# A scan stage with a recurrence beside it: another order of VectorE's instructions in each step

### What is the reference?

```python
# selective scan, over 256 positions of 8 sequences, 512 channels x 16 states
A_bar = 1.0 + A[None] * dt_t[..., None]
h = A_bar * h + B_t[:, None, :] * dt_t[..., None] * x_t[..., None]
y_t = jnp.sum(C_t[:, None, :] * h, axis=-1)
...
# recurrence, over 256 positions
r = decay * r + kt * vt
inp = (qt * r).reshape(B, D) @ Wi.T + bi
gate = jax.nn.sigmoid(inp @ Wg.T + bg)
state = jnp.tanh((gate * state + (1.0 - gate) * inp) @ A.T + inp @ Bm.T)
out = state @ Wo.T + bo
...
scale = 1.0 / jnp.clip(jnp.mean(jnp.abs(w)), 1e-05)
```

### What was edited?

In `steps`, the part of position j+1 (gated state) and its low half go behind the scan of step j, with the long product between them. Three of the scan's five waits, those of step j+1, go right behind the scan of step j. The low half of position j+1 stays the last instruction before the scan of step j+1. What stood ahead of the loop is filled in accordingly. TensorE, ScalarE and GpSimd run the program that they ran before.

```diff
+                def gated(j, u):
+                    tt = TC * (s - 1) + j
+                    dve.wait_ge(tanh_done, tt + 1)
+                    g = gsc[:, bass.ds(j, 1), :].rearrange("p o c -> p (o c)")
+                    dve.tensor_tensor(gs2[:, 0, :], g, s_cur[:, (u + 1) % 2, :], ALU.mult).then_inc(gs_first, 1)
+                    dve.tensor_tensor(gsf[:, :], g, s_cur[:, (u + 1) % 2, :], ALU.mult).then_inc(gsf_done, 1)
+                def scan(j, u):
+                    jj = TC * s + j
+                    dve.wait_ge(hc_ready, jj + 4)
+                    dve.wait_ge(dbx_ready, jj + 1)
+                    dve.tensor_tensor_scan(...).then_inc(scans, 1)
+                def scan_waits(j):
+                    jj = TC * s + j
+                    dve.wait_ge(abar_ready, jj + 1)
+                    dve.wait_ge(h_in, jj + 1)
+                    dve.wait_ge(h_saved, jj + 1)
                 def steps(i, last):
                     for u in range(8):
                         j = 8 * i + u
-                        if s:
-                            dve.wait_ge(tanh_done, tt + 1)
-                            (gated state: two products)
-                            second_half(tt)
+                        end = last and u == 7
+                        if s < NCH:
+                            scan(j, u)
+                            if not end:
+                                scan_waits(j + 1)
+                        if s and not end:
+                            gated(j + 1, u + 1)
                         if s == NCH and u < 3:
                             own.did(dve.tensor_reduce(wpart[:, u, bass.ds(i, 1)], ...))
-                        if s < NCH:
-                            (five waits and the scan)
-                        if s < NCH:
-                            if not (last and u == 7):
-                                ...
-                                drive(u + 1)
+                        if s < NCH and not end:
+                            ...
+                            drive(u + 1)
+                        if s and not end:
+                            second_half(TC * (s - 1) + j + 1)
                 if s < NCH:
                     entries()
                     dve.wait_ge(bc_loaded[0], 16 * ((NS // 2) * s + 1))
-                    drive(0)
                 else:
                     dve.wait_ge(in_b1, 16 * 3)
+                if s:
+                    gated(0, 0)
+                if s < NCH:
+                    drive(0)
+                if s:
+                    second_half(TC * (s - 1))
+                if s < NCH:
+                    scan_waits(0)
```

More of the change, by code:

```diff
@@ L1190, in entries @@
                     dve.sem_inc(entry_ready, 1)
+                def gated(j, u):
[8 more added lines that the diff above has]
+                    dve.wait_ge(dbx_ready, jj + 1)
+                    dve.tensor_tensor_scan(hh[:, u % 2].rearrange("p b t -> p (b t)"), gbank[u % 2][:, :],
+                                           dbx[:, u % 2].rearrange("p b t -> p (b t)"), 0.0,
+                                           ALU.mult, ALU.add).then_inc(scans, 1)
+                def scan_waits(j):
[3 more added lines that the diff above has]
+                    dve.wait_ge(h_saved, jj + 1)
                 def steps(i, last):
@@ L1194, in steps @@
                         j = 8 * i + u
-                        tt = 64 * (s - 1) + j
-                        if s:
-                            dve.wait_ge(tanh_done, tt + 1)
-                            g = gsc[:, bass.ds(j, 1), :].rearrange("p o c -> p (o c)")
-                            dve.tensor_tensor(gs2[:, 0, :], g, s_cur[:, (u + 1) % 2, :], ALU.mult).then_inc(gs_first, 1)
-                            dve.tensor_tensor(gsf[:, :], g, s_cur[:, (u + 1) % 2, :], ALU.mult).then_inc(gsf_done, 1)
-                            second_half(tt)
+                        end = last and u == 7
[5 more added lines that the diff above has]
+                            gated(j + 1, u + 1)
                         if s == NCH and u < 3:
@@ L1206, in steps @@
                                                       apply_absolute_value=True))
-                        if s < NCH:
[L1208 to L1216, removed]
-                        if s < NCH:
-                            if not (last and u == 7):
-                                if u % 4 == 3:
-                                    dve.wait_ge(bc_loaded[(u // 4 + 1) % 2], 16 * ((NS // 2) * s + i + 1 + (u == 7)))
-                                drive(u + 1)
+                        if s < NCH and not end:
+                            if u % 4 == 3:
+                                dve.wait_ge(bc_loaded[(u // 4 + 1) % 2], 16 * ((NS // 2) * s + i + 1 + (u == 7)))
+                            drive(u + 1)
+                        if s and not end:
+                            second_half(TC * (s - 1) + j + 1)
                 if s < NCH:
```

### Where does the old version spend its time?

The page is one execution under the profiler, slowest core; times in us unless marked ns, Lnnn a source line. Parts: engine busy times, 40 slices in busy tenths (PEclk is TensorE's granted clock), DMA queues, the critical chain, the costliest instruction groups (busy, mean ns, idle before and its releaser), DMA issues. The chain is left out here.

```text
span 2213.9 us, 42253 instructions
## 1 busy us (share of the span) xinstructions
PE 1773.4 (80%) x12784; PEld 1107.6 (50%) x12784; DVE 1509.8 (68%) x4130; ACT 940.0 (42%) x3076; POOL 361.6 (16%) x301
## 2 busy tenths in 40 slices
PE   6667788878897886875659898879999999747785
PEld 2113444444444443552336566546666666546674
DVE  5996889588958885347867877835666666613556
ACT  3442454345424551125755556525555555402221
POOL 0660355035503550000000000000000000020001
PEclk8889878988787888557868989989999999959988
DMA  4221121112101211009300000000000000032220
GB/s 175 66 67 40 29 57 48 41 39 57 48 22 39 57 48 29 38 7 230 59 1 1 2 0 1 0 1 8 6 5 5 4 5 4 1 86 81 80 79 15
DMA packets 54949, 87.43 MB, mean 39 GB/s; under 512 B 16126, under 2 KB 32895, under 8 KB 52160
## 3 DMA queue, kind: packets, MB, share of 16 engines
q1 hardware_dynamic: 53024, 82.02, 13.6%
q0 software_dynamic: 1824, 4.21, 0.6%
HBM read 70.44 MB, written 14.46 MB: 38 GB/s over the span
## 5 line engine op out<-in xcount | busy, mean ns | idle before, releaser
L1800 PE MATMUL ybank<-scan_out,ident 128*128 128x512 f32 x512 | 371.2, 818 | 126.9 <-POOL scan_out L1683 125.4
L1683 POOL TENSOR_TENSOR scan_out<-scan_out,bc 128x512 f32<-128x512 f32 x256 | 323.6, 1265 | 513.7 <-DVE gs L1165 395.0
L1214 DVE TENSOR_TENSOR_SCAN scan_out<-gbank,dbx 128x512 f32<-128x512 f32 x256 | 313.2, 1224 | 35.4 <-ACT dbx L701 8.3
L1800 PEld LDWEIGHTS ybank<-scan_out,ident 128*128 128x128 f32 x512 | 94.6, 231 | 207.6 <-POOL scan_out L1683 206.5
L1780 PE MATMUL cbank<-gs,a_part 128*128 128x8 f16 x5120 | 173.1, 168 | 31.6 <-DVE gs L1200 27.3
L697 ACT ACTIVATE gbank<-ee,a_coef 128x504 f32<-128x504 f32 x256 | 175.0, 684 | 6.9 <-issue 6.8
L1169 DVE TENSOR_TENSOR dbx<-um,bc 128x504 f32<-128x504 f32 x256 | 175.5, 685 | 0.6 <-DVE entry L1188 0.3
L1780 PEld LDWEIGHTS cbank<-gs,a_part 128*128 128x128 bf16 x5120 | 154.4, 100 | 37.3 <-DVE gs L1200 36.7
L1702 POOL DMA_INDIRECT xs_dram<-x_row,pos_u x16 | 15.7, 979 | 958.9 <-DVEq L1620 954.3
L1773 PEld LDWEIGHTS cbank<-pparts,identb 128*128 128x128 bf16 x768 | 67.8, 112 | 179.0 <-issue 165.4
L712 ACT ACTIVATE s_cur<-cbank 128x16 f32<-128x16 f32 x256 | 46.8, 183 | 260.1 <-PE cbank L1780 260.1
(11 more groups left out here) (286 smaller groups left out, 3486.0 us busy)
## 6 DMA issues: line engine op xcount, KB each, us to landing
bc<-bcd SPq DMA_DIRECT2D x64, 512.0 KB, 4.8
w<-in_w SPq DMA_DIRECT2D x11, 1024.0 KB, 4.9
xs_dram<-no_row SPq DMA_DIRECT2D x1, 8995.0 KB, 60.4
m_xs<-xs_dram SPq DMA_DIRECT2D x11, 257.0 KB, 5.2
xTc<-in_xT SPq DMA_DIRECT2D x4, 512.0 KB, 4.7
ctxT<-in_ctxT SPq DMA_DIRECT2D x1, 2048.0 KB, 13.9
xtk<-in_x_tok SPq DMA_DIRECT2D x4, 512.0 KB, 9.7
x_row<-x2c SPq DMA_DIRECT2D x32, 64.0 KB, 2.1
```

The source lines that it names most:

```text
L1214: dve.tensor_tensor_scan(hh[:, u % 2].rearrange("p b t -> p (b t)"), gbank[u % 2][:, :], dbx[:, u % 2].rearrange("p b t -> p (b t)"), 0.0, ...
L1683: pool.tensor_tensor(hc[:, u % 2, :], hh[:, u % 2].rearrange("p b t -> p (b t)"), bc[:, u // 4, 1, :], ALU.mult).then_inc(hc_ready, 1)
L1800: pe.matmul(ybank[u % 4][:, :], ident[:, :], hc[:, u % 2, :], start=False, stop=True, skip_group_check=True).then_inc(hc_used, 1)
```

### What were the times without the change?

| | |
|---|---|
| time, median of three runs | 2225.14 us (2216.09 to 2230.82) |
| the profiled execution: its own time / its span | 2215.81 / 2213.9 us |
| granted TensorE clock, mean | 0.855 |
| busy: PE / DVE / ACT / POOL | 1773.4 / 1509.8 / 940.0 / 361.6 us |
| L1214 DVE scan | x256, mean 1224 ns |
| L1169 DVE long product | x256, mean 685 ns |
| L1200 DVE gated state, high half | x256, mean 171 ns |
| L1683 POOL product with C | x256, mean 1265 ns |
| L712 ACT tanh | x256, mean 183 ns |

### What happened to the run time?

About level: a run takes 0.48% more time than it did.

| | before | after |
|---|---|---|
| median of 20 runs | 2216.73 us (2209.63 to 2230.82) | 2227.53 us (2215.84 to 2244.09) |
| ratio, 95% interval | | 1.0048 [1.0025, 1.0072] |
| span of the profiled execution | 2213.9 us | 2221.8 us |
| granted clock, mean | 0.855 | 0.842 |
| stages 1, 2, 3, first to last scan (63 steps each) | 153.5, 153.5, 153.8 us | 156.7, 157.2, 159.0 us |

The kernel became slower by half a per cent. Stages 1 to 3 lost 12.1 us in the two profiled executions, stage 4 lost 3.0.

A forecast was written before the change was run, and what follows sets the result against it. In stages 1 to 3 VectorE's own sum was taken to bind at the upper clock and TensorE at the lower; 17 us gained there less 5 us in stage 4 made 12 us faster, 2213 us, range 2185 to 2240.

The forecast's parts named there:

- What bounds the stages before the change: Stages 1 to 3 before: VectorE's sum, 2.36 us a step at the upper clock; TensorE, 2.50 us at the lower.
- The ring: Stages 1 to 3, two steps from low half to low half: 4.4 us at the upper clock, 5.3 at the lower.
- The share of steps at the lower clock: Stages 1 to 3: a third of the steps at the lower level, giving a mean step of 2.36 us.
- six steps in ten at the lower level: Stages 1 to 3, strongest way to the other side: a step of 2.48 us, the kernel 2236 us.
- the 17 us: Stages 1 to 3: gain over 192 steps from a mean step 0.09 us under the old one.
- VectorE's own time: Stages 1 to 3 after the change: 0.28 us less a step without its gaps, 2.08 us.
- The sum over weights in stage 4: Stage 4: 0.42 us between gated state and low half 24 times, about 0.23 of it showing, 5 us lost.

### Why was the prediction wrong?

The prediction forecast 12 us faster; the kernel became 11 us slower (2227.5 us for 2216.7, 0.48%). The main cause lies in the stages that run scan and recurrence beside each other. There the changed order makes a step shorter while TensorE's clock is at its upper level (2.23 us for 2.40) and longer while it is at the lower one (2.75 us for 2.51), and the share of steps at the lower one rose from 0.39 to 0.50. The mean step rose from 2.44 to 2.50 us, 12 us over the three stages. That 2227.5 us lies in the forecast range, 2185 to 2240, says little for the prediction: the range held both signs, and its base, a median of three runs, was 8 us above the median of 20.

**What bounds the stages before the change: right.** The prediction said that VectorE's own sum binds at the upper clock and TensorE at the lower one. With the clock held at the upper level the old order's gated state began more than 0.25 us after the tanh's end in 181 of 183 steps, so VectorE was late and not the tanh; at the lower level the kernel before took 2.51 us a step, and around 500 us its TensorE worked 7 us on end, 499.9 to 506.9 us, without a gap.

**The ring: right, and its sizes nearly so.** The prediction said that the long product, once it stands between gated state and low half, lies on a ring of two steps through GpSimd's product, the accumulation, the recurrence's matmuls and the tanh, and gave 2.20 us a step at the upper clock and 2.67 at the lower. Measured: 2.23 and 2.75 us. Four things bear the ring out. In the changed kernel the gated state began within 0.25 us of the tanh's end in 167 of 183 steps, in the kernel before in 53. With the old order put back and only the three waits left where the change put them, the kernel took 2215.1 us, 0.9989 [0.9956, 1.0021] of before. With half of each accumulation left out, the changed order took 2180.1 us and the old order 2212.7 us: the change pays once the accumulation is short. And with two more matmuls a step that held the clock at 0.96 to 0.98 over these stages, the changed order took 2169.9 us (0.978 of before) and the old order 2210.3 us (0.997).

**The share of steps at the lower clock: wrong, and this is the step that failed.** The prediction took from the clock of the kernel before that a third of the steps run at the lower level, let that stand for the kernel after, and got a mean of 2.36 us and 17 us gained. Already for the kernel before that was too low: the granted clock was 0.80 in each of the three stages, and between levels of 1.00 and 0.50 (as the runs with more matmuls and with halved accumulations show them) this is 0.40 of the time, or, with the step times above, 0.39 of the steps. After the change the clock was 0.74, 0.74 and 0.70: 0.55 of the time and 0.50 of the steps. The two levels then add up to the measured mean, 2.23 + 0.52 x 0.50 = 2.49 us (2.50 measured). The change breaks even at a share of (2.44 - 2.23) / 0.52 = 0.40, so at the share of before it would have been worth about nothing in these stages, and nearly all of the 12 us came with the higher share. The share went with the order in two more kernels: with only the sum of stage 4 moved, the changed order again had a clock of 0.74, 0.75 and 0.70 in these stages; the old order with the three waits moved had 0.79, 0.80 and 0.78. Of the accumulations 88 of 192 took over 1.9 us after the change, 53 of 192 before. The prediction did name this case, six steps in ten at the lower level and 2.48 us a step, but beside its sum and not in it.

Three smaller points. The step at the lower level was 2.75 us and not 2.67, 8 us over half of 192 steps. And the 17 us set a mean of 2.36 us at a share of a third against the measured mean of 2.45 us; the prediction's own old steps, 2.36 and 2.50 us, give 2.41 at that share, so on like terms it had 9 us to gain there. VectorE's own time, put at 2.08 us a step, was 2.16; the ring being longer, that made no difference to the time.

The spread of the 20 runs does not place the cause. Longer times go with a lower mean clock, but they do so as well with the old order and halved accumulations (2209.3 us at 0.767, 2225.8 us at 0.761), where the profiled run stood at 0.50 through all these stages.

The Trainium skill, in "TensorE: Matmul & The Clock Gate", Part 1, says that of the two states of TensorE's clock the throttled one is the default and that activity releases the throttle. The runs agree: with more matmuls in each step the clock was 0.96 to 0.98 over these stages, with half of each accumulation left out it was 0.50.

**The sum over weights in stage 4: right in kind, a little too large.** The prediction put 5 us on the sum, because it comes between gated state and low half; that stage took 3.0 us longer, and with the sum moved behind the low half it went back to 84.6 us from 88.4.

**What is left.** Stages 1 to 4 lost 15 us in the profiled executions, the spans differ by 7.9 us. The self-attention of layer 1, which the change does not touch, took 286.0 us where it took 293.6. This was not this pair alone: from the last tanh to the end, the four profiled runs with the changed order took 1226 to 1229 us, the four with the old order 1236 to 1249 us. What sets it is not shown, so of a difference between whole times only the part in stages 1 to 4 can be put to the ring and the sum. Why the changed order draws the lower clock more often was not parted further: its steps of 2.1 and 3.2 us in turn may have to do with it, but no run took that alone.

### What carries over to other kernels?

Before an instruction is moved, follow the ring it lands on through all engines, and count how many steps the ring spans: 0.4 us put between a source and what it releases, on a ring of two steps, cost 0.24 us a step here at the lower clock, although the engine that runs it was the busiest one and lost its gaps. Where a loop changes between two clock levels, work out the step at both, and the share at which the change breaks even; don't take the share from the old profile as given, since it rose from 0.39 to 0.50 here with a new order on another engine. The same edit was worth 11 us of loss as it stood, and 40 us of gain (31 of them in the stages it touches) with two matmuls a step that do nothing but hold the clock up.

### What did the runs show of the hardware?

Work added to TensorE made the kernel faster: two matmuls of 512 columns a step, 0.59 us together, came with a granted clock of 0.96 to 0.98 over stages 1 to 3 where it was 0.70 to 0.74, and 58 us came off the changed kernel's median (2227.5 to 2169.9), 49 of them in these stages by the traces (472.9 to 423.7 us). TensorE's busy time does not tell the level in these traces: over a stage it was busy 135 of 141 us at 0.96 to 0.98, 113 of 144 us at 0.50 (halved accumulations, changed order), and in stage 4 79 of 86 us, also at 0.50 (kernel before).

With only the waits moved, the long product started earlier behind the scan, while GpSimd's product still ran, and its median rose from 659 to 745 ns. The tile's rows, before and with the waits moved (duration min/median/max in ns):

```profile
L1169 DVE TENSOR_TENSOR dbx<-um,bc x256: 655/659/845, 44.5 to 833.8; 128x504 f32<-128x504 f32 x128
```

```profile
L1169 DVE TENSOR_TENSOR dbx<-um,bc x256: 655/745/974, 44.0 to 826.4; 128x504 f32<-128x504 f32 x128
```

In one step with the waits moved it began at 303.84 us and took 0.74 us, and GpSimd's product ended at 304.04. The duration goes with the overlap in the kernel before, too: the 183 long products that overlapped a product of GpSimd by at most 0.15 us took 0.66 us (median), the 55 with 0.15 to 0.20 us took 0.73, the 18 with over 0.25 us took 0.84. The Trainium skill, in "SBUF — State Buffer", "SBUF: two separate sides", says that VectorE and GpSimd share a pair of ports that whichever starts first holds for its whole instruction, and that a VectorE instruction with two inputs in SBUF needs it against a GpSimd instruction that reads SBUF. The trace agrees in direction, with 0.09 us more for an overlap of 0.20 us; it does not show how the pair is held. So part of the gap taken from VectorE came back as a longer instruction: with the waits moved VectorE's idle time fell from 0.26 to 0.14 us a step, and its busy time rose from 2.18 to 2.27 us.
